# A new order of the first stage of an audio tower on all four engines, with the expert weights transposed behind its last step

### What does this kernel compute?

```python
h = _L0_tok_ref(x, W, b)              # filter of 128 taps, powers of tau per feature
h = h + attn(_layernorm(h), ...)      # q, k, v; elu + 1; kv summed over tokens; _ln; 128->512->128; _ln
h = h + ffn(_layernorm(h), ...)       # router, top 2 of 8, silu gate, experts' outputs weighted
# in attn:
x = _ln(src + attn, g1, be1)
ff = relu(x @ W1 + b1) @ W2 + b2
return _ln(x + ff, g2, be2)
# in ffn:
topk_val, topk_idx = top_k(x @ router_w.T + router_b, 2)
y = einsum('bteh,edh->bted', silu(h1) * h2, fc2_w) + fc2_b
```

### Which lines change?

Every engine's list of pieces gets another order, and some pieces belong to another batch than before. GpSimd's list, each piece with its batch:

| before | after |
|---|---|
| dest, send 0-7 (i-5) | inverse deviation h (i) |
| bias of hkeep (i-1) | send 7-8 (i-5) |
| inverse deviation r2 (i-3) | gain of n2 (i-3) |
| send 7-8 (i-5) | send 8-10 (i-5) |
| inverse deviation h (i) | bias of hkeep (i) |
| gain of n2 (i-3) | inverse deviation h2 (i-3) |
| send 8-10 (i-5) | inverse deviation r1 (i-1) |
| inverse deviation r1 (i-1) | dest, send 0-5 (i-4) |
| inverse deviation h2 (i-3) | inverse deviation r2 (i-2), send 5-7 (i-4) |

In the other engines the attention's output is transposed back, projected and normalised a step later in their lists (i-2), the feed-forward block runs over two steps (i-2 and i-3), and the slots are worked out at the head of a step (i-5). ScalarE takes the values before the two functions of the keys, and q's two functions stand a whole step's boundary apart. The weights' transposes leave the steps; TensorE makes them behind its last step into three banks in turn, and ScalarE alone copies them out.

```diff
@@ GpSimd, step @@
-                cuts = (3, 3, 7) if isinstance(i, int) and i == B + 2 else (7, 8, 9)
+                b = i
+                if live(b):
+                    inv_std(b, mv_h, rstd_h, "h", s["src_ready"])
                 b = i - 5
+                if live(b):
+                    send(b, 1 - par, 7, 8)
+                b = i - 3
+                if live(b):
...
+                    need(pool, s["n2_ready"], b + 1)
+                    nc.gpsimd.tensor_tensor(t3(n2[:]), t3(n2[:]), bc(g2_bc), ALU.mult).then_inc(s["n2g_ready"], 1)
+                b = i - 5
+                if live(b):
+                    send(b, 1 - par, 8, 10)
...
+                b = i - 4
                 if live(b):
                     need(pool, s["slot_i_ready"], b + 1)
...
+                    send(b, par, 0, 5)
+                b = i - 2
                 if live(b):
                     inv_std(b, mv_2, rstd_2, "r2", s["n2_ready"])
...
+                b = i - 4
+                if live(b):
+                    send(b, par, 5, 7)
@@ helper, VectorE and GpSimd @@
+        def steady(eng, sem, value):
+            if not isinstance(value, int):
+                value = eng.snap(value)
+            eng.wait_ge(s["consts_ready"], CONSTS)
+            need(eng, sem, value)
@@ VectorE, step: the head @@
+                b = i - 5
+                if live(b):
+                    need(dve, s["prefix_done"], b + 1)
...
+                    nc.vector.tensor_copy(slot_i[:, 1 - par, :, :], slot[:]).then_inc(s["slot_i_ready"], 1)
+                b = i - 2
+                if live(b):
+                    need(dve, s["r1_rstd"], b + 1)
+                    shift(b, mv_1, rstd_1, shift_1, "r1", s["n1_ready"])
+                b = i - 4
+                if live(b):
...
+                    normalise(b, [n3x[:, par, 0, t, 0:D] for t in range(NT)], kept(b), mv_3, rstd_3, s["h2_rstd"], s["n3_ready"])
@@ ScalarE, behind the pipeline @@
-            def evacuate_weights(n):
-                if n % 2 == 0:
-                    act.wait_ge(s["fc_transposed"], n + 1)
-                    nc.scalar.activation(weights_to(n), psB[:, 0, :], ACT.Copy).then_inc(s["fc_even"], 1)
-
-            pipeline(act, step, evacuate_weights)
+            pipeline(act, step)
+
+            for n in range(12):
+                act.wait_ge(s["fc_transposed"], n + 1)
+                nc.scalar.activation(weights_to(n), psB[:, n % 3, :], ACT.Copy).then_inc(s["fc_put"], 1)
@@ TensorE, step: some of it @@
+                b = i - 2
+                if live(b):
+                    need(pe, s["attnT_ready"], b + 1)
...
+                    last.then_inc(s["proj_done"], 1)
+                b = i - 5
+                if live(b):
+                    need(pe, s["taken_ready"], b + 1)
+                    need(pe, s["base_ready"], b)
...
+                    last.then_inc(s["prefix_done"], 1)
...
+                b = i - 3
+                if live(b):
+                    need(pe, s["hid_ready"], 8 * b + 8)
+                    ffn2(b, 0, 2)
+                    ffn2(b, 2, NT).then_inc(s["ffn2_done"], 1)
@@ TensorE, behind the pipeline @@
+            pipeline(pe, step)
+
+            pe.wait_ge(s["fc_centred"], 1)
+            pe.wait_ge(s["n1_ready"], B)
+            for n in range(12):
+                need(pe, s["fc_put"], n - 2)
                 for c in range(4):
                     raw = tile(fc1T, n * 4 + c) if n < 8 else tile(fc2T, (n - 8) * 4 + c)
-                    last = nc.tensor.transpose(psB[:, n % 2, c * 128:(c + 1) * 128], raw, ident[:])
+                    last = nc.tensor.transpose(psB[:, n % 3, c * 128:(c + 1) * 128], raw, ident[:])
                 last.then_inc(s["fc_transposed"], 1)
```

More of the change, by code:

```diff
@@ L224, in build, with pipeline @@
         FIRST, DEPTH = 6, 5
-        def pipeline(eng, step, drain=None):
+        def pipeline(eng, step):
             for i in range(FIRST):
@@ L507, in step @@
             def step(i, par):
+                b = i - 2
+                if live(b):
+                    if isinstance(b, int) and b == 0:
+                        act.wait_ge(s["folded"], 4)
+                    need(act, s["q_done"], b + 1)
+                    need(act, s["num_done"], b)
+                    nc.scalar.activation(rq[:].rearrange("p (c n) -> p c n", c=2), psB[:, 0:2, 0:HALF], ACT.Relu, bias=cols[:, BQ:BQ + 1]).then_inc(s["q_act"], 1)
+                b = i - 4
+                if live(b):
+                    need(act, s["h2_ready"], b)
+                    need(act, s["n2g_ready"], b)
+                    normalise(b, n2, [tile(r2, t) for t in range(NT)], shift_2, rstd_2, "r2", s["n2_ready"])
@@ new lines, in step @@
+                b = i - 3
+                if live(b):
+                    hidden(b, 2)
+                b = i - 5
+                if live(b):
+                    need(act, s["gap_ready"], b + 1)
+                    need(act, s["p2_ready"], b)
+                    nc.scalar.activation(odds[:], gap[:], ACT.Exp).then_inc(s["odds_ready"], 1)
+                b = i - 3
+                if live(b):
+                    hidden(b, 3)
+                    hidden(b, 4)
+                b = i - 5
+                if live(b):
+                    need(act, s["n3_ready"], b + 1)
+                    nc.scalar.activation(n3x[:, 1 - par, 1, :, 0:D], n3x[:, 1 - par, 0, :, 0:D], ACT.Copy).then_inc(s["n3_copied"], 1)
@@ new lines, in step @@
+                b = i - 3
+                if live(b):
+                    hidden(b, 5)
+                    hidden(b, 6)
+                b = i - 2
+                if live(b):
+                    need(act, s["attn_transposed"], b + 1)
+                    need(act, s["proj_done"], b)
+                    nc.scalar.activation(attnT[:, 0:512], psB[:, 2, :], ACT.Copy)
+                    nc.scalar.activation(attnT[:, 512:TP], psB[:, 1, 0:128], ACT.Copy).then_inc(s["attnT_ready"], 1)
+                b = i - 1
@@ new lines, in step @@
+                if live(b):
+                    need(act, s["src_transposed"], b + 1)
+                    need(act, s["proj_done"], b - 1)
+                    nc.scalar.activation(srcT[:, 1 - par, 0:512], psA[:, 0, :], ACT.Identity, bias=cols[:, LIFT:LIFT + 1])
+                    nc.scalar.activation(srcT[:, 1 - par, 512:TP], psA[:, 1, 0:128], ACT.Identity, bias=cols[:, LIFT:LIFT + 1]).then_inc(s["srcT_ready"], 1)
+                b = i - 3
+                if live(b):
+                    hidden(b, 7)
@@ new lines, in step @@
+                b = i
+                if live(b):
+                    if isinstance(b, int) and b == 0:
+                        act.wait_ge(s["setup_dve"], SETUP)
+                        act.wait_ge(s["lift_ready"], 1)
+                    need(act, s["x_transposed"], b + 1)
+                    need(act, s["u_ready"], b)
+                    nc.scalar.activation(xs[:, K:K + 500], psA[:, 0, 0:500], ACT.Copy, scale=norm[:, bass.ds(b, 1)])
+                    nc.scalar.activation(xs[:, K + 500:], psA[:, 1, 0:250], ACT.Copy, scale=norm[:, bass.ds(b, 1)]).then_inc(s["xs_ready"], 1)
@@ L600, in step @@
[L600 to L619, removed]
@@ L764, in step @@
             def step(i, par):
-                if isinstance(i, int) and i == 1:
-                    dve.wait_ge(s["weights_loaded"], WEIGHTS)
-                    fold()
-                if isinstance(i, int) and i == 3:
-                    centre()
+                b = i - 5
+                if live(b):
+                    need(dve, s["prefix_done"], b + 1)
+                    prefix = psC[:, 1, 448:448 + (NT + 1) * NE].rearrange("p (t e) -> p t e", e=NE)
+                    need(dve, s["base_ready"], b)
+                    need(dve, s["slot_p_ready"], b)
+                    nc.vector.tensor_tensor(slot_e[:], prefix[:, 0:NT, :], base[:].unsqueeze(1).broadcast_to([128, NT, NE]), ALU.add).then_inc(s["slot_e_ready"], 1)
+                    need(dve, s["slot_e_ready"], b + 1)
+                    nc.vector.tensor_tensor(base[:], prefix[:, NT, :], base[:], ALU.add).then_inc(s["base_ready"], 1)
+                    for k in range(2):
+                        last = nc.vector.tensor_tensor(slot_p[:, k, :, :], chosen[:, k, :, :], slot_e[:], ALU.mult)
+                    last.then_inc(s["slot_p_ready"], 1)
+                    need(dve, s["slot_p_ready"], b + 1)
+                    nc.vector.reduce_sum(slot[:], slot_p[:], AX.X).then_inc(s["slot_ready"], 1)
+                    need(dve, s["slot_ready"], b + 1)
+                    nc.vector.tensor_copy(slot_i[:, 1 - par, :, :], slot[:]).then_inc(s["slot_i_ready"], 1)
+                b = i - 2
+                if live(b):
+                    need(dve, s["r1_rstd"], b + 1)
+                    shift(b, mv_1, rstd_1, shift_1, "r1", s["n1_ready"])
+                b = i - 4
+                if live(b):
+                    if not isinstance(b, int) or b >= 2:
+                        need(dve, sent[par], 80 * (b - (par)))
```

(162 more changed lines are left out.)

321 lines of the change are left out of this document (62 added, 259 removed).

### What did one profiled run look like?

The page is one execution under the profiler, slowest core; times in us unless marked ns, Lnnn a source line. Parts: engine busy times, 40 slices in busy tenths (PEclk is TensorE's granted clock), DMA queues, the critical chain, the costliest instruction groups (busy, mean ns, idle before and its releaser), DMA issues.

```text
span 825.1 us, 17516 instructions
## 1 busy us (share of the span) xinstructions
PE 630.9 (76%) x4777; PEld 576.2 (70%) x4777; DVE 558.9 (68%) x2148; ACT 420.7 (51%) x1014; POOL 520.4 (63%) x572
## 2 busy tenths in 40 slices
PE   2668788888778887888877734399999999999300
PEld 1557587777767777777766533299999999999300
DVE  3355778777787677776766356277777777777365
ACT  1225566667566676567655521155555555555200
POOL 2111035787778877788776777267878777777500
PEclk9979899999999999999999955599999999999755
DMA  4600001111110111110000112323333333332399
GB/s 108 178 19 2 18 20 30 32 41 48 44 38 27 46 47 39 57 37 29 25 22 20 33 32 72 83 76 90 95 94 92 90 90 90 90 95 81 106 366 319
DMA packets 76151, 60.22 MB, mean 73 GB/s; under 512 B 11554, under 2 KB 69684, under 8 KB 76116
## 3 DMA queue, kind: packets, MB, share of 16 engines
q1 hardware_dynamic: 52980, 33.51, 14.9%
q0 software_dynamic: 12416, 21.20, 7.6%
q10 hardware_dynamic: 10720, 5.11, 2.1%
HBM read 32.43 MB, written 27.28 MB: 72 GB/s over the span
## 4 chain that ended last, share of the span: by engine, by line
POOL 37%; issue 19%; DVE 18%; PE 15%; DMA 6%; ACT 3%; SPq 1%; DVEq 1%; POOLq 1%; ACTq 0%
POOL yrows L473 14%; POOL xrows L402 13%; DVE stats L730 4%; DMA fc1T<-yrows 3%; PE psA L1259 3%; PE psB L1259 3%; DVE src L747 3%; PE psC L1270 3%; POOL rstd L390 3%; POOL hkeep L430 2%; POOL rstd_h L390 2%; POOL turns L471 2%; DVE mv L735 2%; DVE stats_h L730 2%; DVE hkeep L875 1%
## 5 line engine op out<-in xcount | busy, mean ns | idle before, releaser
L402 POOL DMA_INDIRECT xrows<-n3x,slot_i x160 | 189.0, 1181 | 49.0 <-issue 47.2
L473 POOL DMA_INDIRECT yrows<-n3x,hidT x164 | 162.6, 991 | 37.8 <-issue 25.8
L660 ACT ACTIVATE n3x<-attn,hidT 128x128 f32<-128x128 f32 x164 | 57.0, 394 | 90.9 <-DVE attn L973 90.9
L990 DVE COPY fc_now<-fc1T 128x512 f32 x164 | 65.4, 440 | 51.5 <-issue 51.4
L390 POOL TENSOR_TENSOR rstd<-mv,neg_half 128x5 f32<-128x5 f32 x48 | 63.4, 1322 | 45.6 <-DVE mv L735 45.2
L1054 PE MATMUL psC<-x1T,w 128*128 128x320 f32 x256 | 88.5, 451 | 0.6 <-ACT x1T L543 0.3
L1259 PE MATMUL psA<-km,fc_now 128*128 128x128 f32 x656 | 88.0, 278 | 0.0
L1259 PE MATMUL psB<-km,fc_now 128*128 128x128 f32 x656 | 87.5, 277 | 0.0
L1270 PE MATMUL psC<-tail,srcT 128*128 128x128 f32 x656 | 86.7, 275 | 0.0
L504 ACT ACTIVATE hidT<-psC,cols 128x320 f32<-128x320 f32 x128 | 64.9, 550 | 40.6 <-PE psC L1054 40.5
L1061 PE MATMUL psC<-w,hidT 128*128 128x128 f32 x640 | 81.9, 275 | 0.0
(11 more groups left out here) (216 smaller groups left out, 1373.6 us busy)
## 6 DMA issues: line engine op xcount, KB each, us to landing
hidT<-xrows SPq DMA_DIRECT2D x164, 65.0 KB
xin<-in_x SPq DMA_DIRECT2D x16, 375.0 KB
hidT<-yrows SPq DMA_DIRECT2D x8, 640.0 KB, 7.8
fc1T<-yrows SPq DMA_DIRECT2D x8, 640.0 KB, 8.6
yrows<-n3x,hidT POOLq DMA_INDIRECT x164
xrows<-n3x,slot_i POOLq DMA_INDIRECT x160, 2.7
out<-src ACTq DMA_DIRECT2D x8, 256.0 KB, 6.9
out<-srcT ACTq DMA_DIRECT2D x8, 256.0 KB, 7.6
```

Of the source, the lines that this page charges most:

```text
L402: pool.indirect_dma_start(xrows[:, :], bass.IndirectOffsetOnAxis(slot_i[0:n, par, k, t:t + 1], 0), n3x[0:n, par, k, t, :], None, compute_o ...
L473: pool.indirect_dma_start(yrows[:, :], bass.IndirectOffsetOnAxis(xj[:, r, v, D + 1:].bitcast(i32), 0), yj[:, r, v, :], None, compute_op=AL ...
L660: last = nc.scalar.activation(yj[:, r, v, :], y_b[:, 1 - q, v, :], ACT.Copy, scale=xj[:, r, v, D:D + 1])
L990: last = nc.vector.tensor_copy(fc1_now[:, q, v, :], fc1T[:, bass.ds(e * (2 * HID), 2 * HID)])
```

### How fast was the old version?

| what | before |
|---|---|
| median of 3 runs | 828.49 us (827.03 to 831.99) |
| the profiled execution | 827.28 us, span 825.1 us |
| busy PE / DVE / ACT / POOL | 630.9 / 558.9 / 420.7 / 520.4 us |
| first and last indirect send of the first stage begin at | 138.3 and 520.9 us |
| inputs' last batch kept (ScalarE, hkeep) begins at | 411.5 us |
| mean granted TensorE clock | 0.916 |

### What was predicted before the run?

The prediction took GpSimd to bound the kernel where the change acts. It summed 828.5 - 16 (settled steps) - 5 (drain) = 807 us, with a range of 792 to 823 us.

### Faster or slower?

New time over old: 0.9503, so faster.

| | before | after |
|---|---|---|
| median beside it | 827.76 us (827.03 to 831.99, 4 runs) | 786.78 us (785.41 to 788.04, 4 runs) |
| ratio, 95% interval | | 0.9503 (0.9464 to 0.9542) |
| span of the profiled execution | 825.1 us | 783.4 us |
| busy PE / DVE / ACT / POOL | 630.9 / 558.9 / 420.7 / 520.4 us | 629.6 / 552.1 / 425.0 / 515.3 us |

The kernel became 5.0% faster, 41 us where 21 were forecast. The engines do the same work; what went is waiting.

The account below looks back on a forecast made before the run.

Parts of the forecast that it names:

- GpSimd bounds the kernel where the change acts: Settled step of 26.2 us before the change: GpSimd busy 20.9 us, TensorE 22.0, VectorE 19.5, ScalarE 17.3.
- About 24 of the 26.2 us that no order can remove: Settled step: GpSimd's 20.9 us busy plus its losses ahead of indirect sends, 12.0 us in four steps, mostly issue.
- Some 60% of GpSimd's waits of 2.4 us a step, 16 us: Step 5 to step 15: eleven settled steps each regain 1.45 us of GpSimd's waits for VectorE; TensorE must keep step.
- The fill is a chain, and I count nothing there: Fill of the pipeline: a chain through all engines, so no gain was counted.
- About 5 us in the drain: Behind the last input step: sends begun a step earlier leave fewer and fill GpSimd's 10.3 us of waits, saving 5.
- I count nothing for the weight transposes: Behind TensorE's last step: twelve groups take about as long as the last batch's ten sends, at least 15 us.
- The strongest way to the other side, a broken chain between two lists: Settled steps of 27 us instead of 26.2, costing 9 us, and weight transposes sticking out some 5 us: 842 us.

### Why was the prediction right in direction and too small?

**The main cause.** The order of the four engines' lists, taken together, opened a ring that went through GpSimd and VectorE once a step. In the old kernel GpSimd took the power of the second norm, VectorE went on from it to the moments and then the slots, and GpSimd made eight sends and the bias before it took that power again: 26.2 us around. A settled step fell from 26.2 to 24.0 us, 23 of the 41 us; another 12.6 us came in the fill, where the next batch's first norm now starts sooner. With one more power of 1.2 us on GpSimd the old kernel's step grew by 1.2 us (836.8 us against 826.3), at a granted TensorE clock of 1.00 and of 0.94 alike. The new kernel's step stayed at 24.0 us in the mean (788.1 us in one execution, where the kernel after took 785.4 to 788.0). With 1.1 us more of products on TensorE the new kernel's step grew by 1.1 us, to 803.1 us. So before, the step was closed through GpSimd and its waits for VectorE; after, it is TensorE's own run, 22.3 us busy and 1.6 us of waits. Of the rest of the gain 4.7 us are in the drain, where GpSimd waits less.

**"GpSimd bounds the kernel where the change acts": right of before.** The old step lengthened by the whole of the added power, while 1.6 us more of TensorE busy, at a lower clock, did not lengthen it.

**"About 24 of the 26.2 us that no order can remove": the number came out, its reason did not.** The prediction added GpSimd's busy time and what it loses ahead of its sends, 20.9 + 3.0 us. The step did come to 24.0 us, but the new kernel takes 1.2 us more of GpSimd work in the same 24.0 us, so GpSimd's own limit lies lower. The floor that was met is TensorE's. Part of GpSimd's "busy" is waiting too: the power of 1.2 us shows 1.72 us in the new kernel, each time that it begins during the instruction with which VectorE merges q's two functions.

**"Some 60% of GpSimd's waits of 2.4 us a step, 16 us": the term was too small.** The cut to 60% was made for TensorE, which was said to need its share. It had 4.3 us of waits a step in the old kernel, and the same reordering cut those to 1.6 us. Measured: 2.3 us a step, 23.0 us from the power of step 5 to that of step 15. That is ten steps; the prediction counted eleven, and ten at its 1.45 us would be 14.5 us. GpSimd's waits gave 2.0 of the 2.3 us (9.6 us in four steps became 1.7). Most of the rest is that its sends and powers took some 0.4 us a step less, which the prediction did not expect and no run explains.

**"The fill is a chain, and I count nothing there": this is the step that failed.** From GpSimd's power for the first norm in the first step to that in the sixth, the fill took 132.5 us before and 120.0 us after: 12.6 us, nearly a third of the gain. It is a chain, but one that passed through the order of VectorE's list, and a chain of that kind is what a new order shortens. The first step alone went from 25.7 to 19.3 us, because on VectorE the next batch's statistics now stand ahead of the attention's masks, where it otherwise waited for TensorE. With the statistics and the normalisation put back behind the attention, that step took 25.8 us again, although the fold of the weights stayed in its new place and TensorE's clock was 1.00 in it, as after. The next three steps together gained 5.7 us and the fifth 0.5; of the 12.1 us gained in the first four steps, 9.7 are still there with GpSimd's old list, so most of it is the order on the other three engines. How they share the rest was not taken apart, nor what the clock has in it: in the second and third step it was 0.80 and 0.89 before, 0.86 and 0.91 after.

**"About 5 us in the drain": the size was right, the first reason wrong.** The stretch behind the last input step fell by 4.7 us. It was said that fewer sends would be left there, and that the sends would fill GpSimd's waits. Behind GpSimd's sixteenth and last power for the first norm there were 51 sends before and 53 after, so that the size came out so near is in part luck. In both kernels a batch's sends begin right behind its slots; only the names of the steps moved. What went are GpSimd's waits there, from 11.3 to 4.3 us, most of it one wait of 4.5 us for ScalarE's second norm; two more sends took some of it back.

**"I count nothing for the weight transposes": right.** They were expected to take about as long as ten sends, 15 us. Their 8.4 us behind TensorE's last step end at 471.3 us, 10 us ahead of the last send's end, and TensorE waits 17.9 us behind them.

**The strongest way to the other side, a broken chain between two lists: not in this change, but real.** It was priced at 0.8 us a step, for a new order in which one engine's list asks for work before another has done it. Three kernels showed such chains. With GpSimd's list alone put back, the step was about 29 us and the kernel 860.9 us; with GpSimd's new list alone in the old kernel, about 31 us and 882.9 us; with the first norm alone put back behind the attention, about 29 us and 862.5 us. A list that does not match costs 2 to 7.5 us a step against either matched set of lists. That holds the loss of clock too: TensorE's granted clock was 0.88 to 0.94 in the settled steps of all three, and 1.00 before and after. With the norm put back, some 1.6 to 2.7 us a step are the clock, an estimate from TensorE's busy time (24.0 and 25.1 us against 22.4).

The miss in sum: 23.0 instead of 16 us for the settled steps, 12.6 instead of 0 for the fill, 4.7 instead of 5 for the drain, 1.4 instead of 0 for the rest.

### What carries over to other kernels?

An engine's waits inside a ring are not room: add a small piece of work to the engine that is suspected, or to its rival, and see whose microseconds the step takes over. Look at the granted clock of the same steps, so that a slower TensorE is not taken for the added work. When a software pipeline gets a new order, cost the fill and the drain as well, by asking at each step which in-order list holds back work that is already ready. And change the lists of all engines together: one list of another schedule was worth more loss here than the whole reordering gained.

### What did the runs show of the hardware?

- A power of 128 x 5 on GpSimd takes 1.17 to 1.20 us alone and 1.72 us when it begins 0.17 us behind the start of VectorE's merge of q, which reads two tiles of 128 x 640 and takes 0.82 us: it ends 1.07 us behind the merge's end. The two rows, from the timelines of VectorE and GpSimd after:

```profile
284.53 0.82 DVE L866 SCALAR_TENSOR_TENSOR qm<-qm,rq 128x640 f32<-128x640 f32 x1
```

```profile
284.70 1.72 POOL L396 TENSOR_TENSOR rstd_h<-mv_h,neg_half 128x5 f32<-128x5 f32 x1
```

  The Trainium skill, "SBUF — State Buffer", section "Who interferes with whom", states that a VectorE instruction with two inputs in SBUF contends with a GpSimd instruction that reads SBUF. By that rule this is one waiting for the other, and the trace agrees: 1.72 us against 1.20 us. In the kernel with the extra power the same instruction began 0.24 or 0.59 us behind the merge's start, in turn, and took 1.65 or 1.33 us (at 333.93 and 310.24 us). It ended 1.06 to 1.07 us behind the merge's end each time.
- The issue ahead of an indirect send is about 0.3 us in every kernel read here (11.4 to 12.4 us for 40 or 41 sends), whatever the order around it.
- TensorE sets a step at 93% busy (22.3 of 24.0 us); the other 1.6 us are three short waits that stayed the same when 1.1 us of products were added.
- TensorE's granted clock was 1.00 in the settled steps of the kernels before and after, where it was busy 84% and 93% of a step. With one more power in the kernel before it was 0.94 in most steps; their TensorE busy time rose from 22.0 to 23.6 us, and they took 27.4 us as at 1.00.
